# Gate tiles of a SwiGLU read by tanh and product straight from the PSUM bank

## The edit

ScalarE takes tanh of each gate tile from `misc`, in three instructions instead of one, each two slots after the slot of its matmul. VectorE multiplies (tanh + 1) by `misc` into a new tile `silu2` and then sets `misc` free; the copy to `gate` is gone, and the up job keeps one product of two. Gate 1 goes from slot 4 to slot 6, the projection from slot 6 to slot 7.

```diff
-FFN_JOBS = [(3, "gate", 0), (4, "gate", 1), (16, "gate", 2), (22, "up", 0), (28, "up", 1), (30, "up", 2)]
+FFN_JOBS = [(3, "gate", 0), (6, "gate", 1), (16, "gate", 2), (22, "up", 0), (28, "up", 1), (30, "up", 2)]
-POST_SLOT = 6
+POST_SLOT = 7
-TANH_GATE_SLOT = 18
+TANH_GATE_LAG = 2
...
-        tanh_gate = sb("tanh_gate", [P, HC, UNIT])
+        silu2 = sb("silu2", [P, HC, UNIT])
+        tanh_gate = sb("tanh_gate", [P, 2, UNIT])
...
-                if k == TANH_GATE_SLOT:
-                    act.wait_ge(misc_free, jobs.filled("gate", i, HC - 1))
-                    nc.scalar.activation(tanh_gate[:], gate[:], ACT.Tanh, scale=0.5).then_inc(gate_tanh_done, 1)
+                for name, u, arg in jobs.at(g - TANH_GATE_LAG):
+                    if name == "gate":
+                        act.wait_ge(misc_filled, jobs.filled("gate", u, arg))
+                        nc.scalar.activation(tanh_gate[:, arg % 2, :], misc[:], ACT.Tanh, scale=0.5
+                                             ).then_inc(gate_tanh_done, 1)
...
                 elif name == "gate":
-                    nc.vector.tensor_copy(gate[:, arg, :], misc[:]).then_inc(misc_free, 1)
+                    dve.wait_ge(gate_tanh_done, u * HC + arg + 1)
+                    nc.vector.scalar_tensor_tensor(silu2[:, arg, :], tanh_gate[:, arg % 2, :], 1.0, misc[:],
+                                                   ALU.add, ALU.mult).then_inc(misc_free, 1)
                 elif name == "up":
-                    dve.wait_ge(gate_tanh_done, u + 1)
-                    nc.vector.scalar_tensor_tensor(tanh_gate[:, arg, :], tanh_gate[:, arg, :], 1.0, gate[:, arg, :],
-                                                   ALU.add, ALU.mult)
                     dve.drain()
-                    nc.vector.scalar_tensor_tensor(gate[:, arg, :], tanh_gate[:, arg, :], 0.5, misc[:],
+                    nc.vector.scalar_tensor_tensor(gate[:, arg, :], silu2[:, arg, :], 0.5, misc[:],
                                                    ALU.mult, ALU.mult).then_inc(misc_free, 1)
```

## The computation

```python
def ref(x):                        # x: 4 x 1024 x 128, f32
    xn = layernorm(x)
    # attention: 16 heads of 8, q and k normalised per head
    q, k, v = split(xn @ Wqkv.T + bqkv)
    q, k = rms_norm(q, qn_w), rms_norm(k, kn_w)
    s = softmax(q @ k.T / sqrt(8)) @ v
    s = s @ Wproj.T + bproj
    # gated feed-forward, hidden size 384
    gate = xn @ (w_gate / 127).T
    up   = xn @ (w_up / 127).T
    g = silu(silu(gate) * up @ (w_down / 127).T)
    return x + s * g
```

## Baseline

| | |
|---|---|
| time, median of 3 (range) | 631.54 us (631.09 to 632.98) |
| profiled execution: its own time | 629.43 us |
| profiled execution: span | 627.6 us |
| TensorE matmul busy | 533.6 us, 85% |
| ScalarE busy | 496.1 us, 79% |
| VectorE busy | 248.8 us, 40% |
| chain that ended last | TensorE 63%, ScalarE 12%, issue 11%, DMA queue of SyncE 7%, VectorE 4% |
| ScalarE idle until scores of TensorE | 85.3 us |
| mean granted TensorE clock | 0.953 |

### Its profile

How to read it: one execution, slowest core, us unless ns; L and a number is a source line. 1 busy time by engine, 2 the same in 40 slices (tenths; PEclk the granted TensorE clock), 3 DMA queues, 4 the chain that set the end, 5 groups by cost and what they waited for, 6 DMA issues and landing times.

```text
span 627.6 us, 9368 instructions
## 1 busy us (share of the span) xinstructions
PE 533.6 (85%) x3584; PEld 165.8 (26%) x3584; DVE 248.8 (40%) x617; ACT 496.1 (79%) x373; POOL 29.3 (5%) x28
## 2 busy tenths in 40 slices
PE   0526719999999998999999998999899989998993
PEld 0322202333223322332223222323133212322231
DVE  3673115624563336523563337334441313131222
ACT  2114807988898988897898889898889999889982
POOL 1020002000110011000110011000200000000000
PEclk9965958999999998999999999999999999999997
DMA  7002240122002100301012100311021100000000
GB/s 204 2 25 101 101 175 2 55 84 80 1 33 103 64 22 1 128 33 60 1 48 89 68 18 13 122 48 39 0 94 59 68 2 2 1 17 1 1 2 18
DMA packets 26814, 31.12 MB, mean 50 GB/s; under 512 B 5392, under 2 KB 14480, under 8 KB 26768
## 3 DMA queue, kind: packets, MB, share of 16 engines
q1 hardware_dynamic: 25472, 29.38, 13.0%
q10 hardware_dynamic: 1296, 1.12, 0.6%
HBM read 3.22 MB, written 10.49 MB: 22 GB/s over the span
## 4 chain that ended last, share of the span: by engine, by line
PE 63%; ACT 12%; issue 11%; SPq 7%; DVE 4%; DMA 2%; DVEq 1%; POOL 0%; ACTq 0%
PE heads_o L480 29%; PE scores L466 16%; ACT probs L614 11%; PE misc L504 7%; SPq L304 3%; PE misc L511 3%; SPq L308 3%; PE misc L492 3%; PE misc L500 1%; PE misc L410 1%; DMA norm_w<-in_kn_w 1%; DMA qk_rows<-post_room 1%; PE scores L426 1%; DVE heads_t L821 1%; SPq L296 1%
## 5 line engine op out<-in xcount | busy, mean ns | idle before, releaser
L614 ACT ACTIVATE probs<-scores 128x1536 f32<-128x1536 f32 x342 | 473.0, 1457 | 86.0 <-PE scores L466 85.3
L480 PE MATMUL heads_o<-probs,v_all 128*9 128x512 f32 x2048 | 267.3, 602 | 17.0 <-DVE heads_t L821 16.7
L466 PE MATMUL scores<-q_stack,k_stack 32*128 32x512 f32 x1024 | 168.7, 498 | 33.8 <-ACT probs L614 23.5
L466 PEld LDWEIGHTS scores<-q_stack,k_stack 32*128 32x128 f32 x1024 | 63.6, 184 | 240.6 <-ACT probs L614 156.9
L480 PEld LDWEIGHTS heads_o<-probs,v_all 128*9 128x9 f32 x2048 | 32.6, 89 | 92.5 <-issue 72.0
L504 PE MATMUL misc<-xT,w_ffn 128*128 128x512 f32 x96 | 55.0, 655 | 1.7 <-DVE xT L778 1.3
L821 DVE STREAM_TRANSPOSE heads_t<-heads_o 128x512 f32<-128x512 f32 x32 | 23.0, 717 | 80.9 <-PE heads_o L480 61.3
L796 DVE SCALAR_TENSOR_TENSOR tanh_gate<-tanh_gate,gate 128x512 f32<-128x512 f32 x24 | 16.6, 693 | 62.5 <-PE misc L504 62.5
L793 DVE COPY gate<-misc 128x512 f32<-128x512 f32 x24 | 16.4, 683 | 52.2 <-PE misc L504 52.2
L511 PE MATMUL misc<-w_ffn,gate 128*128 128x128 f32 x192 | 29.9, 292 | 0.0
L511 PEld LDWEIGHTS misc<-w_ffn,gate 128*128 128x128 f32 x192 | 23.8, 190 | 21.9 <-issue 21.2
(11 more groups left out here) (88 smaller groups left out, 239.0 us busy)
## 6 DMA issues: line engine op xcount, KB each, us to landing
q_stack<-parts SPq DMA_DIRECT2D x112, 64.0 KB, 1.9
k_stack<-parts SPq DMA_DIRECT2D x112, 64.0 KB, 1.9
qk_rows<-parts SPq DMA_DIRECT2D x14, 512.0 KB, 3.4
x_all<-in_x SPq DMA_DIRECT2D x8, 256.0 KB, 5.6
out<-post_room SPq DMA_DIRECT2D x8, 256.0 KB, 2.3
k_stack<-post_room SPq DMA_DIRECT2D x16, 64.0 KB, 1.9
q_stack<-post_room SPq DMA_DIRECT2D x16, 64.0 KB, 1.9
qk_rows<-post_room SPq DMA_DIRECT2D x2, 512.0 KB, 4.9
```

Source lines behind the costliest of these rows:

```text
L466: last = nc.tensor.matmul(scores[:, g % 2, n % GROUP, :], k_stack[rows, i // 2 % 2, q, t * P:(t + 1) * P].bitcast(F32R), q_stack[rows, i % ...
L480: last = nc.tensor.matmul(heads_o[j * VW:j * VW + VC, :], v_all[:, i // 2 * KT + t, 4 * q + j, :], probs[:, g % PRING, pos, :], start=t == ...
L614: nc.scalar.activation(probs[:, g % PRING, 0:some, :], scores[:, g % 2, 0:some, :], ACT.Exp, scale=SCORE_SCALE).then_inc(probs_ready, 1)
```

## Forecast, written ahead of the run

The prediction took these stretches to be bound by TensorE and ScalarE in turn, through two score buffers. Terms of +16.5, +0.8 and -6.7 us gave net +10.6, plus 3 for the clock: forecast 645 us, range 636 to 655.

## On the chip

The edit cost 3.3% of the run time.

The changed kernel takes 652.83 us (median of 4 runs, 650.25 to 657.67) against 632.26 us (631.09 to 634.84): ratio 1.0329, 95% interval 1.0259 to 1.0398, slower by some 21 us. The profiled execution took 657.67 us, the longest of the four; its span is 655.9 us, 28.3 us over the one before, so losses added up from this trace come out larger than the 21 us between the medians. The other three had mean granted clocks of 0.935 to 0.938, against 0.928 here.

The account below looks back on a forecast made before the run.

Parts of the forecast that it names:

- The wait of the projection: Before score 8, TensorE's projection waits for gate 1's tanh and product: exp 8 comes 2.35 us later, +16.5 over 7 units.
- The clock behind the waits: Behind the longer new TensorE waits, a lower granted clock in some units: perhaps 0 to 8 us, 3 taken.
- The shorter tanh of slot 18: In slot 18, a tanh of 0.64 in place of 1.48 us saves 0.84 in each of 8 units, -6.7 us.
- VectorE to have room: On VectorE, there is room, so the 24 copies of 683 ns that go away are worth little by themselves.
- Unit 0: The unit that has qkv in slot 8 instead of a projection behind gate 1: about +0.8 us.

## Afterwards

### Why the prediction was right, and where its sizes were off

The main cause is as forecast: gate 1 holds the one shared PSUM bank until its tanh and product are done, and the attention projection, which is next on that bank and stands one slot later in TensorE's order, ahead of the next scores, waits for it in 7 of 8 units (1.85 us each, 13.0 us in all); behind these waits TensorE ran at a lower clock. With VectorE's copy of gate 1 alone put back, so that the bank is free ahead of the tanh, the kernel took 628.4 us in place of 652.8 (before the change: 632.3). All three tanh instructions were still there in their slots, so ScalarE's work is not what cost the time.

The forecast was 645 us, 636 to 655, slower at 0.87; 652.8 us lies near the upper end. Point by point:

- **The wait of the projection, reckoned at 2.35 us for each of 7 units.** This was the delay forecast for the exp of slot 8, from the tanh, the product, the projection and the scores that it has to wait for. Right in kind and nearly in size. In the unit for which the prediction added it up, exp 8 came at 229.05; less the 4.61 us by which this unit's exps ran late already (209.85 against 205.24), that is 224.44, 2.7 us later than before the change, where the prediction had 224.05. The bank came free a little earlier than reckoned, and the projection and the scores behind it, reckoned at 1.16 and 0.50 us, took 1.71 and 0.80 at the lower clock.
- **The clock behind the waits, reckoned at 0 to 8 us, 3 taken.** This is the term that was mis-sized. The prediction saw one such drop in the trace before and took it for a matter of some units. In the profiled execution it came behind all seven waits: granted clock 0.59 to 0.67 over the 5 us from each projection, 1.00 there before. (With gate 2's copy alone put back, the projection waited as long, and the clock fell behind six of the seven waits.) Over the whole profiled execution TensorE's busy time rose by 16.7 us with the same matmuls (533.6 to 550.3), and with gate 1's copy back it was 533.7. Between the profiled spans of the changed kernel and of the one with that copy, 655.9 and 626.1, lie 29.8 us; the 13.0 us of waits and 550.3 - 533.7 = 16.6 us of slower work are 29.6. A small part of the 16.6 lies elsewhere: the clock fell also behind a wait of 1.34 us for the transposed input (0.66 over the next 5 us), where it stayed at 1.00 in the other kernel. In this execution, the longest of the four, the low clock thus weighed at least as much as the waits ahead of it.
- **The shorter tanh of slot 18, reckoned at -6.7 us.** Slot 18 now has a tanh of one gate tile in place of three. From the exp of slot 10 to that of slot 18 the changed kernel gained 4.6 us over all units, and 8.6 with the copy of gate 1 back, so it was right within the scatter.
- **What the prediction left out: VectorE is held too.** It took VectorE to have room, which it has as a sum (40% busy before), and did not ask what stands behind the new wait in VectorE's order. VectorE now waits for gate 2's tanh ahead of a later unit's sum of squares, which starts 2.47 us later; GpSimd's normalising follows, and TensorE waited for it ahead of its transposes, five times, 5.6 us in all. Slots 18 to 26 lost 6.2 us. With gate 2's copy alone put back that loss was gone, and the kernel took 644.6 us.
- **Unit 0, which has no projection behind gate 1, reckoned at +0.8:** 0.2 in slots 3 to 10, too small to matter.

The Trainium skill, "TensorE: Matmul & The Clock Gate", section "Architectural detail: the array is 16× 32×32, not 1× 128×128", says that ScalarE and VectorE are strict first-in, first-out. By that rule a wait in VectorE's stream delays all that stands behind it; the trace agrees, with the sum of squares that started at 247.84, right behind the held product, its data being there from 242.6. The same page of the Trainium skill, section "What's actually happening", has TensorE throttled by default, and activity releasing it; the trace agrees in the unit shown, with a granted clock of 0.66 over the 5 us from the projection that waited and 1.00 over the 5 us after, TensorE being busy throughout both.

The two slot moves that came with the change cost nothing by themselves: 632.3 us with them alone. And the idea of the change is sound: with each tanh one slot after its matmul in place of two, the wait fell to 0.7 us, VectorE's delay was gone, and the kernel took 624.6 us, 0.986 of the time before (0.980 to 0.992). What made it slower was the place of the tanh in ScalarE's order, with the next job for the bank one slot behind.

### What to carry to other kernels

Before a copy out of PSUM is dropped, write down which instruction frees the bank afterwards, what stands ahead of it in that engine's order, and which instruction wants the bank next; a copy of 0.69 us can be what decouples two busy engines. Then look at all that stands behind the new wait on the freeing engine, for its share of busy time does not show it. And where a change puts a new wait of such a length on TensorE (1.85 us here), count slower matmuls behind it as well: in the profiled execution they cost some 16 us beside 13.0 us of waiting.

### What the runs showed of the hardware that was not expected

A wait of 1.85 us on TensorE was followed by a low granted clock (0.59 to 0.67 over the next 5 us) seven times out of seven in the changed kernel, though TensorE was busy up to the wait and again from its end. In the kernel with gate 2's copy, with the same waits, it was six times out of seven: behind the first, of 1.85 us too, the clock was 1.00. In the kernel with gate 1's copy, without the wait, it was 1.00 over the 5 us from each of the seven projections. A shorter wait can do it or not: behind the one of 1.34 or 1.35 us for the transposed input in unit 3, which all six traces have, the clock over the next 5 us was 0.66 in two of them (the changed kernel and the one with each tanh a slot earlier) and 1.00 in the other four.

Tanh of 128x512 took ScalarE 622 ns from SBUF in the mean and 618 from PSUM (medians 622 and 592), side by side in the kernel with gate 1's copy: reading the bank in place is no dearer.
